# Fold, sums and maxima on column halves of TensorE; the steady loops of three engines written out

## What was changed

`fold`, the sums and the maxima are each computed as products whose weights span all 128 partitions and whose outputs are column halves of 64, where the maxima and sums had weights of 64x32 and the fold 128x128. `delta` becomes `side`, four blocks of 32 columns. `own` and `own_max` hold four ranges in place of two; VectorE reduces maxima over the ranges from one bank, and takes the reciprocal of the sums straight from PSUM, without the reduction into `den`. The fold is issued after the transposes of its cycle, and no longer ahead of them. TensorE's loop over pairs within a head is written out for heads 1 to 7 (the loop over two heads stays); VectorE's and ScalarE's loops hold four pairs each iteration, that is 32 cycles (VectorE from pair 8 on).

```diff
@@ -44,6 +44,7 @@
 ATT_LAG = O_LAG + 1
 TAIL = ATT_LAG - CYCLES + 1
 BEHIND = 3
+UNROLLED = 4
 NEG = -9000000000000000.0
 NEG_STORED = -2.0 ** 53
 LOWEST = -3.0e38
@@ -112,7 +113,8 @@
     c.adj_raw = weights[:, :, :, :].bitcast(BF16).rearrange("p b k c -> p b (k c)")
     c.ident = sb("ident", [P, P], F32)
     c.fold = sb("fold", [P, DH], F32)
-    c.delta = sb("delta", [P, QT], F32)
+
+    c.side = sb("side", [P, RANGES * QT], F32)
     c.s_ident = sem("s_ident")
     c.masks = MaskSteps(c, sem)
     return c
@@ -269,11 +271,13 @@
             for t in range(2):
                 masks.load(pool, adj, t, t)
             pool.memset(c.fold[:, :], 0.0).then_inc(c.s_ident, 1)
-            pool.memset(c.delta[:, :], 0.0).then_inc(c.s_ident, 1)
-            for n, (tile, width, base) in enumerate([(c.fold, DH, 0), (c.fold, DH, -DH)]
-                                                    + [(c.delta, QT, -QT * r) for r in range(RANGES)]):
+            pool.memset(c.side[:, :], 0.0).then_inc(c.s_ident, 1)
+            quarters = [c.side[:, QT * g:QT * g + QT] for g in (0, 2, 3)]
+            for n, (tile, width, base) in enumerate([(c.fold[:, :], DH, 0), (c.fold[:, :], DH, -DH)]
+                                                    + [(quarter, QT, -QT * r) for quarter in quarters
+                                                       for r in range(RANGES)]):
                 pool.wait_ge(c.s_ident, 4 + n)
-                pool.affine_select(out=tile[:, :], in_=tile[:, :], compare_op=ALU.not_equal, fill=1.0,
+                pool.affine_select(out=tile, in_=tile, compare_op=ALU.not_equal, fill=1.0,
                                    base=base, pattern=[[-1, width]], channel_multiplier=1).then_inc(c.s_ident, 1)
             for t in range(2, PRE_MASKS + 2):
                 pool.wait_ge(masks.s_conv, 2 * (t - 1))
@@ -320,20 +324,19 @@
     o_sb = sb("o_sb", [P, 2, ROWS])
     att_sb = sb("att_sb", [P, 2, RB, DH])
     cmax = sb("cmax", [P, 2, 2])
-    own = sb("own", [P, 2])
-    own_max = sb("own_max", [P, 2, 2, 2])
+    own = sb("own", [P, RANGES])
+    own_max = sb("own_max", [P, 2, 2, RANGES])
     nmax = sb("nmax", [P, 2, 2])
     rsum = sb("rsum", [P, 2, TILES])
-    den = sb("den", [P, 2, RB])
     rden = sb("rden", [P, 2, RB])
 
     ps = psum("ps", [P, 2, 2, KW])
     pt = psum("pt2", [P, 2, TB, P])
     po = psum("po", [P, 2, KW])
 
-    s_qk, s_msk, s_own_max, s_col, s_max, s_exp, s_xt, s_t, s_pt, s_pv, s_o, s_sum, s_den, s_fold, s_rden, s_att = (
+    s_qk, s_msk, s_own_max, s_col, s_max, s_exp, s_xt, s_t, s_pt, s_pv, s_o, s_sum, s_fold, s_rden, s_att = (
         sem(f"s_{n}") for n in ("qk", "masked", "own_max", "columns", "max", "exp", "x_turned", "t", "pt", "pv",
-                                "o", "sum", "den", "fold", "rden", "att"))
+                                "o", "sum", "fold", "rden", "att"))
     s_own = sem("s_own")
     s_q = [sem(f"s_q{a}") for a in range(2)]
     s_k = [sem(f"s_k{e}") for e in range(2)]
@@ -350,9 +353,13 @@
         for p in range(2):
             for k in range(CPP):
                 cycle(p, k)
-        with eng.Fori(2, PAIRS) as p:
+        for p in range(2, UNROLLED):
             for k in range(CPP):
                 cycle(p, k)
+        with eng.Fori(1, PAIRS // UNROLLED) as q:
+            for j in range(UNROLLED):
+                for k in range(CPP):
+                    cycle(UNROLLED * q + j, k)
         for k in range(TAIL):
             cycle(PAIRS, k)
 
@@ -381,17 +388,10 @@
                     scores(2 * n, s, a, 2 * w, 0, e)
                 u, old, _, v, summed = cycle_at(p, k, SUM_LAG + 1)
                 if summed and v == 0:
-                    pe.wait_ge(s_den, old + 1)
+                    pe.wait_ge(s_rden, old + 1)
                 if there:
                     ge(pe, s_max, n)
                     scores(2 * n + 1, s, a, 2 * w + 1, 1, e)
-                u, s, a, w, done = cycle_at(p, k, O_LAG)
-                if done and w == 0:
-                    pe.wait_ge(s_o, s + 1)
-                    for b in range(RB):
-                        last = pe.matmul(po[:, a, b * P:b * P + DH], o_sb[:, a, b * P:(b + 1) * P], c.fold[:, :],
-                                         start=True, stop=True)
-                    last.then_inc(s_fold, 1)
                 u, s, a, w, turning = cycle_at(p, k, T_LAG)
                 if turning:
                     pe.wait_ge(s_exp, 2 * u + 2)
@@ -401,6 +401,15 @@
                             last = pe.matmul(pt[:, m, y, :], pr[a][:, 2 * w + m, XW + y * P:XW + (y + 1) * P],
                                              c.ident[:, :], is_transpose=True, start=True, stop=True)
                     last.then_inc(s_t, 1)
+                u, s, a, w, done = cycle_at(p, k, O_LAG)
+                if done and w == 0:
+                    pe.wait_ge(s_o, s + 1)
+                    for b in range(RB):
+                        for half in range(2):
+                            q = b * P + half * DH
+                            last = pe.matmul(po[half * DH:(half + 1) * DH, a, b * P:b * P + DH],
+                                             o_sb[:, a, q:q + DH], c.fold[:, :], start=True, stop=True)
+                    last.then_inc(s_fold, 1)
                 for w in range(BURSTS):
                     _, s, a, first, adding = cycle_at(p, k, V_LAG + w)
                     if not adding or first:
@@ -431,23 +440,21 @@
                     n = cycle_at(p, k, 0)[0]
                     pe.wait_ge(s_msk, 2 * n + 2 if not isinstance(n, int) else min(2 * n + 2, TILES * STEPS))
                     passed(pe, s_pe_passed)
-                    for j in range(TPB):
+                    for j in range(2):
                         for half in range(2):
-                            dims = slice(half * DH, (half + 1) * DH)
-                            last = pe.matmul(ps[QT * j:QT * j + QT, 1, half, DH:DH + RB], c.delta[dims, :],
-                                             rsum[dims, a, :].rearrange("p (b j) -> p b j", j=TPB)[:, :, j],
-                                             start=True, stop=True)
+                            last = pe.matmul(ps[half * DH:(half + 1) * DH, 1, 0, 2 * RANGES:2 * RANGES + RB],
+                                             c.side[:, QT * j:QT * j + DH],
+                                             rsum[:, a, :].rearrange("p (b j) -> p b j", j=TPB)[:, :, 2 * half + j],
+                                             start=j == 0, stop=j == 1)
                     last.then_inc(s_sum, 1)
                 n, _, _, _, there = cycle_at(p, k, 0)
                 if there:
                     pe.wait_ge(s_own_max, n + 1)
                     passed(pe, s_pe_passed)
-                    for r in range(RANGES):
-                        for half in range(2):
-                            dims = slice(half * DH, (half + 1) * DH)
-                            last = pe.matmul(ps[QT * r:QT * r + QT, 1, half, 0:4], c.delta[dims, :],
-                                             own_max[dims, k % 2, :, :].rearrange("p m g -> p (m g)"),
-                                             start=True, stop=True)
+                    for half in range(2):
+                        last = pe.matmul(ps[half * DH:(half + 1) * DH, 1, 0, 0:2 * RANGES], c.side[:, DH:2 * DH],
+                                         own_max[:, k % 2, :, :].rearrange("p m r -> p (m r)"),
+                                         start=True, stop=True)
                     last.then_inc(s_col, 1)
 
             for p in range(2):
@@ -458,11 +465,9 @@
                     cycle(p, k, 0)
 
             def whole_head(h, e, loaded):
-                for k in range(CPP):
-                    cycle(SPH // 2 * h, k, e, head=loaded)
-                with pe.Fori(1, SPH // 2) as j:
+                for j in range(SPH // 2):
                     for k in range(CPP):
-                        cycle(SPH // 2 * h + j, k, e)
+                        cycle(SPH // 2 * h + j, k, e, head=loaded if j == 0 else None)
             whole_head(1, 1, 1)
             with pe.Fori(1, H // 2) as g:
                 whole_head(2 * g, 0, g)
@@ -491,8 +496,8 @@
                             .then_inc(s_msk, 1)
 
                     dve.wait_ge(s_msk, 2 * n + 2)
-                    dve.tensor_tensor(own_max[:, k % 2, :, :], cmax[:, k % 2, :].unsqueeze(2).to_broadcast([P, 2, 2]),
-                                      own[:, :].unsqueeze(1).to_broadcast([P, 2, 2]), ALU.mult)\
+                    dve.tensor_tensor(own_max[:, k % 2, :, :], cmax[:, k % 2, :].unsqueeze(2).to_broadcast([P, 2, RANGES]),
+                                      own[:, :].unsqueeze(1).to_broadcast([P, 2, RANGES]), ALU.mult)\
                         .then_inc(s_own_max, 1)
                 u, _, older, v, before = cycle_at(p, k, 1)
                 for m in range(2):
@@ -502,16 +507,14 @@
                         dve.transpose(columns, columns).then_inc(s_xt, 1)
                     if there and m == 0:
```

(19 more changed lines are left out.)

## The computation

```python
h = jnp.maximum(_layernorm(x, axis=-1), 0.0)
q = h.reshape(n, 8, -1).transpose(1, 0, 2) * SCALE
k = x2.reshape(n, 8, -1).transpose(1, 0, 2)
vv = v.reshape(n, 8, -1).transpose(1, 0, 2)
scores = jnp.einsum('hnd,hmd->hnm', q, k)
scores = jnp.where(adj > 0, scores, -9e15)
attn = jax.nn.softmax(scores, axis=-1)
out = jnp.einsum('hnm,hmd->hnd', attn, vv)
x = x + out.transpose(1, 0, 2).reshape(n, -1)
...
```

## Baseline

| | |
|---|---|
| time, median of 3 runs | 3393.78 us (3387.66 to 3394.77) |
| the profiled execution's own time | 3393.17 us, span 3391.5 us |
| TensorE, products | 3195.7 us busy, 94% |
| VectorE | 2963.8 us busy, 87% |
| ScalarE | 1947.5 us busy, 57% |
| TensorE busy in 400 to 800, 1200 to 1600 us | 395.20, 389.01 us of 400 |
| VectorE busy in the same stretches | 373.24, 365.53 us of 400 |
| granted clock of TensorE, mean | 0.982 |

### Its profile

How to read it: one execution, slowest core, us unless ns; L and a number is a source line. 1 busy time by engine, 2 the same in 40 slices (tenths; PEclk the granted TensorE clock), 3 DMA queues, 4 the chain that set the end, 5 groups by cost and what they waited for, 6 DMA issues and landing times. The chain is left out here.

```text
span 3391.5 us, 103555 instructions
## 1 busy us (share of the span) xinstructions
PE 3195.7 (94%) x40192; PEld 1755.4 (52%) x40192; DVE 2963.8 (87%) x5309; ACT 1947.5 (57%) x3380; POOL 155.4 (5%) x293
## 2 busy tenths in 40 slices
PE   2799999999999999999999999999998999699999
PEld 1344445444455454454454544545544444588887
DVE  4799999999999999899999989999997666789996
ACT  2566666666666666566666656666665222355553
POOL 1122100000000000000000000000000000111110
PEclk9899999999999999999999999999999999799999
DMA  8899943334334333433343343333332332798886
GB/s 232 221 214 219 259 145 114 120 124 146 113 117 147 123 121 112 138 116 121 123 147 112 119 134 122 122 119 115 120 121 68 98 110 79 143 182 178 180 179 129
DMA packets 312496, 475.19 MB, mean 140 GB/s; under 512 B 184384, under 2 KB 225344, under 8 KB 282688
## 3 DMA queue, kind: packets, MB, share of 16 engines
q1 hardware_dynamic: 280000, 389.61, 36.7%
q0 software_dynamic: 31696, 81.81, 12.4%
q10 hardware_dynamic: 688, 2.10, 0.2%
HBM read 406.32 MB, written 67.11 MB: 140 GB/s over the span
## 5 line engine op out<-in xcount | busy, mean ns | idle before, releaser
L553 ACT ACTIVATE pr<-pr,nmax 128x1024 f32<-128x1024 f32 x1024 | 1168.3, 1142 | 682.4 <-DVE nmax L505 678.0
L673 DVE CUSTOM_DVE_ANT_0 pr<-ps,mask 128x1024 f32<-128x1024 f32 x1024 | 1212.3, 1221 | 99.6 <-PE ps L369 63.0
L369 PE MATMUL ps<-k_st,q_st 64*32 64x512 f32 x16384 | 1013.4, 598 | 53.4 <-issue 42.8
L502 DVE STREAM_TRANSPOSE pr<-pr 128x768 f32<-128x768 f32 x1024 | 989.8, 969 | 0.6 <-ACT pr L553 0.6
L425 PE MATMUL po<-pr,v_st 128*64 128x256 f32 x6144 | 747.8, 385 | 1.1 <-issue 0.7
L425 PEld LDWEIGHTS po<-pr,v_st 128*64 128x64 f32 x6144 | 407.3, 136 | 231.8 <-issue 65.2
L369 PEld LDWEIGHTS ps<-k_st,q_st 64*32 64x32 f32 x16384 | 301.2, 105 | 328.2 <-issue 309.2
L1085 PE MATMUL p_o<-y_hi,keep_t 128*128 128x512 f32 x1024 | 402.4, 393 | 37.5 <-ACT keep_t L1043 37.5
L1085 PE MATMUL p_o<-y_lo,keep_t 128*128 128x512 f32 x1024 | 401.4, 392 | 0.0
L401 PEld LDWEIGHTS pt<-ident,pr 128*128 128x128 f32 x2048 | 222.2, 144 | 325.0 <-ACT pr L553 317.6
L560 ACT ACTIVATE pt_sb<-pt 128x512 f32<-128x512 f32 x512 | 300.7, 587 | 77.6 <-PE pt L401 76.6
(11 more groups left out here) (76 smaller groups left out, 1650.0 us busy)
## 6 DMA issues: line engine op xcount, KB each, us to landing
mask<-mask_scr SPq DMA_DIRECT2D x224, 1024.0 KB, 5.0
weights<-in_adj POOLq DMA_DIRECT2D x128, 256.0 KB, 7.2
mask_scr<-mask SPq DMA_DIRECT2D x64, 512.0 KB, 4.6
weights<-mask_scr POOLq DMA_DIRECT2D x128, 256.0 KB, 6.2
q_st<-q_scr SPq DMA_DIRECT2D x256, 64.0 KB, 4.5
xs<-in_x SPq DMA_DIRECT2D x4, 2048.0 KB, 27.9
q_scr<-qt SPq DMA_DIRECT2D x32, 256.0 KB, 7.5
att_scr<-att_sb SPq DMA_DIRECT2D x128, 64.0 KB, 4.5
```

The lines of the kernel that those rows point to most:

```text
L369: last = pe.matmul(ps[QT * r:QT * r + QT, m, half, :], q_st[dims, a, QT * j:QT * j + QT], c.k_st[e][dims, r, :], start=True, stop=True)
L502: dve.transpose(columns, columns).then_inc(s_xt, 1)
L553: act.activation(pr[a][:, j, :], pr[a][:, j, :], ACT.Exp, bias=nmax[:, (k - 1) % 2, m:m + 1], accum_out=rsum[:, a, j:j + 1]).then_inc(s_ex ...
L673: return dve.tensor_tensor_reduce(out=out, in0=scores, in1=mask, scale=1.0, scalar=LOWEST, op0=ALU.add, op1=ALU.max, accum_out=top)
```

## Measured

Change in run time: -1.7%.

The changed kernel takes 3336.48 us (median of 4 runs, 3333.08 to 3338.26) against 3392.95 us of the kernel before (4 runs). The ratio is 0.9829, with a 95% interval of 0.9813 to 0.9845: 56.5 us less. The profiled execution took 3333.08 us, its span is 3331.4 us.

What follows compares the result with a forecast made beforehand. The prediction took TensorE as the limit in attention by a little, with VectorE's floor close; loops 24, maxima 36 and fold 17 us made 77 us, less 5 us for the floor, giving 3322 us, range 3285 to 3355 us.

Steps and rivals of the forecast that it cites:

- TensorE was the limit by a little: Attention stage: TensorE's plain cycle takes 4.57 us, its cycles with a fold are longer and VectorE waits there.
- Maxima: TensorE, every attention cycle: four records replace sixteen small ones that took 0.26 us; 0.08 us saved each, 36 us.
- Fold: TensorE, every fourth attention cycle: overlapping halves take some 0.35 us in place of 0.50, 17 us over 112 folds.
- Sums: TensorE in attention: the sums stay about even, while VectorE loses one small reduction.
- Head 0: Attention's first head, held back by the masks: gives little.
- VectorE has a floor of 4.57 us: Attention: VectorE's period where it waits for nobody, 4.57 us, caps the plain cycles.
- the 5 us taken off for the floor: Attention: deduction of 5 us because VectorE caps plain cycles and absorbs TensorE's extra work in the others only in part.
- TensorE's jumps: TensorE's loops over pairs, seven heads: 56 instruction stops of 0.43 us nearly all go, 24 us saved.
- the case for a slower kernel: TensorE's longer body stops 1.5 us per pair, losing 60 us, VectorE adds stops, maxima gain nothing: 3435 us; slower 0.05.

## Looking back

### Why the predicted time held, and which of its terms did not

The main cause of the measured outcome: the column halves are worth 121 us (alone they brought 3396.28 us down to 3274.9), and VectorE's loop over four pairs takes 77 us of that back (with it at one pair the changed kernel took 3259.5 us in place of 3336.48). TensorE's written-out loop adds about 15 us of gain on top of the halves. The sum, 121 + 15 - 77 = 59 us, meets the measured 56.5.

The prediction was 3322 us, in a range of 3285 to 3355. That 3336 lies inside is luck: the halves brought 73 us more than their terms came to, and the loop of VectorE, which had no term, took 77 us away. Step by step:

- That TensorE was the limit by a little, and that the change shortens its cycle: right. A cycle with nothing extra went from 4.57 to 4.42 us.
- Maxima, forecast at 0.08 us a cycle: too small. A plain cycle gave 0.15 us, 67 us over 448 cycles in place of 36. The wait of the scores behind the maxima fell only from 0.22 to 0.18 us (in most cycles 0.17), but they also start 1.78 us after the burst of value products, and no longer 1.88.
- Fold, forecast at 0.50 to 0.35 us: right in kind, a little small. It holds its follower 0.29 us, 24 us less over 112 folds in place of 17.
- Sums, forecast as even: they hold TensorE 0.20 us where they held it 0.22, and in the undisturbed stretch of the kernel with VectorE's loop at one pair their cycle went from about 4.83 to 4.64 us, mostly for the same earlier start of the maxima. Beyond the plain cycle's 0.15 that is some 0.05 us, 6 us over 112 cycles.
- Head 0, said to give little: in the trace with the halves alone its eight pairs took 11 us less (8 and 4 us for the first and the second four).
- That VectorE has a floor of 4.57 us and caps the plain cycles: this step failed. With TensorE shorter, VectorE's period fell to 4.43 us at once. In a plain cycle it had stood still for about 0.13 us, below what the profile prints. What I read as an engine's own period was in part its neighbour's. In the changed kernel's plain cycle its instructions follow each other without a gap, so its floor is 4.43 us at most; whether it is the limit there now was not tested. So the 5 us taken off for the floor were not due, and the mis-sized maxima, fold and sums could all show: these terms came to 48 us (36 + 17 - 5), and the halves brought 121. From the traces, 67 + 24 + 6 + 11 us are those of the points above, and some 7 us are TensorE's own stops, which fell from 37.5 to 30.2 us, 115 us together. No run takes the halves apart, so these shares are read from the spacing of the cycles and not measured one by one.
- TensorE's jumps, forecast at 24 us: mis-sized, and dependent on the rest. On top of the halves, writing the loop out brought about 15 us. Alone on the kernel before it brought nothing (ratio 1.0017, 1.0001 to 1.0033): the cycle with the jump got shorter there, but other cycles grew irregularly, and what lengthened them stays open. A pair has 378 TensorE instructions in the built program of the kernel before and 326 with the halves, so less has to be fetched in the same time. That this is why the gain appears only there is argued, not shown.
- VectorE's own loop: the sum had no term for it. It was touched only in the case for a slower kernel, behind TensorE's stops and without a price of its own. The chip showed the reverse: TensorE's long code hardly stopped, and VectorE's, at 458 instructions a body in place of 118, stopped at 11 of its 13 jumps back. At the other two TensorE stopped for its own jump over two heads, so nothing can be told of them.

The stop itself costs VectorE 4.77 to 4.96 us, and more comes on top because TensorE then sits idle and comes back at a lower clock: behind the one at 727 us the granted clock was 0.66 from 730 to 735 us, a part of it at the lower of its two levels, and 32 score records took 3.57 us instead of 1.95. Against the kernel with VectorE's loop at one pair, a stretch of four pairs with one such stop took 4.6 to 7.2 us more, 6.2 on average and 68.6 us for the eleven; most of the rest of the 77 lies in the two stretches with TensorE's own stop (4.5 us) and the last four pairs (2.3 us). The stops follow the length of VectorE's body, and nothing else in the change. With TensorE's and ScalarE's code as in the changed kernel, a body of one pair (116 instructions) and one of two pairs (230) gave 3259.5 and 3258.7 us with no stop. With four pairs on the kernel without halves the stops came back and it took 3471.9 us, 2.1% slower than before. The Trainium skill, page Runtime: NRT & Kernel Launch, section Instruction fetch mechanics, says that a taken branch out of the two blocks of 256 instructions held on the engine has to fetch its target first. A body of 230 fits in two blocks, and one of 458 lies in three unless it starts near the start of one. By that rule the trace agrees if the long body does lie in three, which no run here shows.

### What to carry to other kernels

Write a loop out only on the engine whose jump shows as time on the path, and count the instructions of the body that results: on VectorE a body of 230 jumped back for nothing that shows, one of 458 stopped for 4.9 us at 11 of 13 jumps. When two engines move in lockstep, equal periods don't tell which has a floor. Add up the durations of one engine's instructions, and compare the start of each with the end of the one before it, before calling its period a limit. A predicted time that is met doesn't show that the terms were right: here two errors of some 75 us cancelled. For many tiny products on TensorE, count records and the distance to the neighbours on both sides: the products' own slot was the smaller part of what they cost.

### What the runs showed of the hardware that was not expected

- A stop of one engine for instructions is charged on a second one through the clock. In the changed kernel VectorE stopped eleven times for 4.77 to 4.96 us. TensorE sat idle for 4.2 to 4.6 us each time and then took 3.38 to 3.67 us for 32 score records that take 1.95 us at the full clock. A stretch of four pairs with such a stop became up to 7.2 us longer.
- TensorE mostly stopped 0.44 us at a jump back over one pair of 378 instructions and 0.33 to 0.47 us over one of 326. At the jump over two heads it stopped 6.4 to 6.8 us (once 7.5), both when the body holds loops of its own, as before, and when it is 5190 instructions of straight code.
- Straight code isn't free of stops on TensorE. With its loop alone written out on the kernel before there were 24 waits of the scores for instructions, 24.2 us, two of them the jumps of 6.5 and 6.7 us and one of the others 3.89 us, and the kernel gained nothing by it.
